# Convolution-kernel stage of a four-layer network: channels on the partitions instead of tokens

### What does this kernel compute?

```python
eh = _gelu(_ln(historical_data @ hist_W + hist_b, hist_ln_g, hist_ln_b))   # 16 x 1601 x 256, _ln over the 256 channels
aw = _gelu(eh @ ctx_W1 + ctx_b1) @ ctx_W2 + ctx_b2                         # 256 -> 64 -> 1
aw = jax.nn.softmax(aw, axis=1)                                           # over the 1601 tokens
cc = jnp.sum(eh * aw, axis=1)                                             # 16 x 256
kp = _gelu(_ln(cc @ kg_W1 + kg_b1, kg_ln_g, kg_ln_b)) @ kg_W2 + kg_b2
kernels = jax.nn.softmax(kp.reshape(B, H, K1 * K2), axis=-1)
```

### Which lines change?

Channels now lie on the partitions, as two halves of 128, and tokens run along the free axis, in four chunks of 400 or 401 for each batch. The mean is taken out of the weights and the bias beforehand (`hwc`, `hbc`), so the product is centred when it is made. ScalarE copies it out of PSUM with the bias, and GpSimd squares it. TensorE sums the squares over the channels: the second half of the channels accumulates on the first in a second round, and each chunk has its own group of 32 rows of PSUM. ScalarE takes the root and VectorE the reciprocal of all four chunks at once. TensorE spreads it over 128 partitions, VectorE multiplies, and ScalarE's Gelu applies gain and offset. The second product takes the result as it lies, two chunks in two groups of columns, with no transposes. The third repeats its one weight column 128 times, so that every partition holds the token's weight. VectorE makes the maximum and the two weighted sums over the tokens. The program has no loop: 79 steps are written out, and each engine handles different pairs of chunks in a step, by fixed lags. The removed lines are those of the listing above; of GpSimd's they are shown here too.

```diff
 def history_kernels_stage(nc, stage, A, R, taps):
...
+    CHUNKS = [(0, 400), (400, 400), (800, 400), (1200, 401)]
+    CW = 401
+    NCH, NPR = 4 * B, 2 * B
+    NEH = 5
     W = 2 * P + 2
...
+        x_ps = sc.ps("x_ps", [P, 2, 512])
+        r_ps = sc.ps("r_ps", [P, 2, 512])
+        var_ps = sc.ps("var_ps", [P, 512])
+        mix_ps = sc.ps("mix_ps", [P, 512])
+        aw_ps = sc.ps("aw_ps", [P, 2, 512])
...
+        NSTEP = NCH + 15
+        def chunk(n):
+            return CHUNKS[n % 4]
+        def pair_at(i, lag):
+            return (i - lag) // 2 if (i - lag) % 2 == 0 and 0 <= (i - lag) // 2 < NPR else None
+        def batch_at(i, lag):
+            return (i - lag) // 4 if (i - lag) % 4 == 0 and 0 <= (i - lag) // 4 < B else None
...
-                        g_rows = pre[u][0:rows, tiles[0]:tiles[-1] + 1, :]
-                        shape = [rows, len(tiles), C]
-                        nc.gpsimd.tensor_tensor(g_rows, g_rows, rstd[0:rows, u, tiles[0]:tiles[-1] + 1]
-                                                .unsqueeze(2).broadcast_to(shape), ALU.mult).then_inc(divided, 1)
-                        own_wait(pool, divided, b * NG + (g + 1), passed)
-                        nc.gpsimd.tensor_tensor(g_rows, g_rows, hbeta[0:rows, :].unsqueeze(1).broadcast_to(shape),
-                                                ALU.add).then_inc(normed, 1)
...
+            for n in range(NCH):
+                at, w = chunk(n)
+                b, k = n // 4, n % 4
+                x = eh[b % NEH][:, :, at:at + w]
+                pool.wait_ge(x_kept, 2 * n + 2)
+                if b >= 2 and k == 0:
+                    pool.wait_ge(var_full, b - 1)
+                nc.gpsimd.tensor_tensor(sq[b % 2][:, k, :, 0:w], x, x, ALU.mult).then_inc(squared, 1)
+            nc.gpsimd.memset(rows0[:, :, :], 0.0).then_inc(cleared, 1)
...
+            def first_product(n):
+                at, w = chunk(n)
+                b = n // 4
+                if n == 0:
+                    pe.wait_ge(first_loaded, 16)
+                elif n == 1:
+                    pe.wait_ge(c_loaded[0], 16)
+                elif n % 4 == 0:
+                    pe.wait_ge(c_loaded[b % 2], 16 * (b // 2 + 1))
+                for c in range(2):
+                    if n >= 1:
+                        pe.wait_ge(x_kept, 2 * (n - 1) + c + 1)
+                    nc.tensor.matmul(x_ps[:, c, 0:w], hwc[:, c * P:(c + 1) * P],
+                                     ctxT[b % 2][:, at:at + w], start=True, stop=True).then_inc(x_full, 1)
+            def variance(b):
+                pe.wait_ge(squared, 4 * b + 4)
+                if b >= 1:
+                    pe.wait_ge(rooted, b)
+                for c in range(2):
+                    for k in range(4):
+                        last = nc.tensor.matmul(var_ps[32 * k:32 * k + 32, 0:CW], ones[:, 0:32],
+                                                sq[b % 2][:, k, c, :], start=(c == 0), stop=(c == 1),
+                                                tile_position=(0, 32 * k))
+                last.then_inc(var_full, 1)
+            def spread_root(m):
+                b, j = m // 2, m % 2
+                pe.wait_ge(inverse, b + 1)
+                if m >= 1:
+                    pe.wait_ge(z_done, 2 * m)
+                for side in range(2):
+                    k = 2 * j + side
+                    part = slice(32 * k, 32 * k + 32)
+                    last = nc.tensor.matmul(r_ps[:, side, 0:chunk(k)[1]], sel[part, :],
+                                            rstd[b % 2][part, 0:chunk(k)[1]], start=True, stop=True,
+                                            tile_position=(32 * k, 0))
+                last.then_inc(spread, 1)
+            def mix(m):
+                b, j = m // 2, m % 2
+                pe.wait_ge(eh_done, 2 * m + 2)
+                if m >= 1:
+                    pe.wait_ge(h1_done, m)
+                w = chunk(2 * j + 1)[1]
+                for c in range(2):
+                    for side in range(2):
+                        at = chunk(2 * j + side)[0]
+                        last = nc.tensor.matmul(mix_ps[64 * side:64 * side + 64, 0:w], w1[:, c, :],
+                                                eh[b % NEH][:, c, at:at + w], start=(c == 0), stop=(c == 1),
+                                                tile_position=(0, 64 * side))
                 last.then_inc(mixed, 1)
+            def weigh(m):
+                pe.wait_ge(h1_done, m + 1)
+                if m >= 1:
+                    pe.wait_ge(aw_kept, 2 * m)
+                for side in range(2):
+                    w = chunk(2 * m + side)[1]
+                    half = slice(64 * side, 64 * side + 64)
+                    last = nc.tensor.matmul(aw_ps[:, side, 0:w], w2rep[half, :], h1[m % 2][half, 0:w],
+                                            start=True, stop=True, tile_position=(64 * side, 0))
+                last.then_inc(weighed, 1)
...
+            for i in range(NSTEP):
+                if i < NCH:
+                    first_product(i)
+                if pair_at(i, 8) is not None:
+                    spread_root(pair_at(i, 8))
+                if pair_at(i, 10) is not None:
+                    mix(pair_at(i, 10))
+                if pair_at(i, 11) is not None:
+                    weigh(pair_at(i, 11))
+                if batch_at(i, 5) is not None:
+                    variance(batch_at(i, 5))
...
+            def keep(n):
+                at, w = chunk(n)
+                b = n // 4
+                for c in range(2):
+                    act.wait_ge(x_full, 2 * n + c + 1)
+                    if b >= NEH and n % 4 == 0:
+                        act.wait_ge(pooled, 2 * (b - NEH) + c + 1)
+                    nc.scalar.activation(eh[b % NEH][:, c, at:at + w], x_ps[:, c, 0:w], ACT.Identity,
+                                         bias=hbc[:, c:c + 1]).then_inc(x_kept, 1)
+            def take_root(b):
+                act.wait_ge(var_full, b + 1)
+                if b >= 1:
+                    act.wait_ge(inverse, b)
+                nc.scalar.activation(sd[:, :], var_ps[:, 0:CW], ACT.Sqrt, bias=eps[:, 0:1]).then_inc(rooted, 1)
+            def gelu(m):
+                b, j = m // 2, m % 2
+                at, w = chunk(2 * j)[0], chunk(2 * j)[1] + chunk(2 * j + 1)[1]
+                act.wait_ge(z_done, 2 * m + 2)
+                for c in range(2):
+                    z = eh[b % NEH][:, c, at:at + w]
+                    nc.scalar.activation(z, z, ACT.Gelu, bias=hbeta[:, c:c + 1],
+                                         scale=hg[:, c:c + 1]).then_inc(eh_done, 1)
+            def mixed_gelu(m):
+                w = chunk(2 * m + 1)[1]
+                act.wait_ge(mixed, m + 1)
+                if m >= 2:
+                    act.wait_ge(weighed, m - 1)
+                nc.scalar.activation(h1[m % 2][:, 0:w], mix_ps[:, 0:w], ACT.Gelu, bias=b1[:, 0:1]).then_inc(h1_done, 1)
+            def exp(b):
+                act.wait_ge(negated, b + 1)
+                nc.scalar.activation(aw[b % 2][:, :], aw[b % 2][:, :], ACT.Exp, bias=negm[:, b % 2:b % 2 + 1],
+                                     accum_out=esum[:, b:b + 1]).then_inc(exped, 1)
+            for i in range(NSTEP):
+                if i < NCH:
+                    keep(i)
+                if pair_at(i, 9) is not None:
+                    gelu(pair_at(i, 9))
+                if pair_at(i, 10) is not None:
+                    mixed_gelu(pair_at(i, 10))
+                if batch_at(i, 6) is not None:
+                    take_root(batch_at(i, 6))
+                if batch_at(i, 14) is not None:
+                    exp(batch_at(i, 14))
...
+            def invert(b):
+                dve.wait_ge(rooted, b + 1)
+                if b >= 2:
+                    dve.wait_ge(spread, 2 * (b - 1))
+                nc.vector.reciprocal(rstd[b % 2][:, :], sd[:, :]).then_inc(inverse, 1)
+            def normalise(m):
+                b, j = m // 2, m % 2
+                dve.wait_ge(spread, m + 1)
+                for side in range(2):
+                    n = 2 * m + side
+                    at, w = chunk(n)
+                    dve.wait_ge(squared, n + 1)
+                    z = eh[b % NEH][:, :, at:at + w]
+                    nc.vector.tensor_tensor(z, z, r_ps[:, side, 0:w].unsqueeze(1).broadcast_to([P, 2, w]),
+                                            ALU.mult).then_inc(z_done, 1)
+            def keep_weights(m):
+                b, j = m // 2, m % 2
+                dve.wait_ge(weighed, m + 1)
+                if j == 0 and b >= 2:
+                    dve.wait_ge(pooled, 2 * (b - 1))
+                    dve.wait_ge(negated, b - 1)
+                for side in range(2):
+                    k = 2 * j + side
+                    at, w = chunk(k)
+                    nc.vector.tensor_tensor_reduce(
+                        out=aw[b % 2][:, at:at + w], in0=aw_ps[:, side, 0:w], in1=b2[:, 0:1].broadcast_to([P, w]),
```

(155 more changed lines are left out.)

200 lines of the change are left out of this document (46 added, 154 removed).

### What does the profiler show before the change?

How to read it: one execution, slowest core, us unless ns; L and a number is a source line. 1 busy time by engine, 2 the same in 40 slices (tenths; PEclk the granted TensorE clock), 3 DMA queues, 4 the chain that set the end, 5 groups by cost and what they waited for, 6 DMA issues and landing times. The chain is left out here.

```text
span 6207.0 us, 130164 instructions
## 1 busy us (share of the span) xinstructions
PE 4881.9 (79%) x48777; PEld 2796.5 (45%) x48904; DVE 3694.7 (60%) x10243; ACT 3051.9 (49%) x5808; POOL 1352.7 (22%) x912
## 2 busy tenths in 40 slices
PE   3899999975777559999994588471599999999956
PEld 1333333323444348898893556350133343333324
DVE  5888888837655444444442233313677777777738
ACT  1688888872333323333331334221166666666654
POOL 1111111102333210000003500213444344344112
PEclk6899999986767679999995799685599999999976
DMA  3444444300000042222221422022544544544200
GB/s 101 96 86 86 86 85 87 76 2 32 21 21 16 5 121 68 63 68 64 67 53 53 117 80 85 29 81 71 129 115 98 125 118 99 125 112 93 63 5 14
DMA packets 350359, 452.88 MB, mean 73 GB/s; under 512 B 31112, under 2 KB 269872, under 8 KB 349824
## 3 DMA queue, kind: packets, MB, share of 16 engines
q1 hardware_dynamic: 323984, 355.24, 24.2%
q0 software_dynamic: 25856, 90.29, 5.4%
HBM read 308.79 MB, written 124.05 MB: 70 GB/s over the span
## 5 line engine op out<-in xcount | busy, mean ns | idle before, releaser
L678 ACT ACTIVATE L_at_E<-L_at_ring 128x512 f32<-128x512 f32 (+1 forms) x3328 | 1805.5, 594 | 709.6 <-PE L_at_ring L834 666.7
L743 DVE CUSTOM_DVE_ANT_0 L_at_junk<-L_at_mx,L_at_MB 128x401 bf16<-128x401 f32 x2048 | 1059.1, 574 | 362.3 <-PE L_at_mx L890 320.5
L748 DVE TENSOR_REDUCE L_at_mpart<-L_at_mx 128x2 f32<-128x802 f32 x1024 | 967.7, 989 | 167.6 <-PE L_at_mx L884 160.0
L867 PE MATMUL L_at_o<-L_at_E,L_at_V 128*9 128x256 f32 x13312 | 1051.7, 388 | 9.7 <-issue 2.4
L2875 PE MATMUL L_at_c_ps<-L_at_band,L_at_A 128*128 128x129 f32 x6144 | 746.4, 278 | 21.6 <-issue 20.3
L2875 PEld LDWEIGHTS L_at_c_ps<-L_at_band,L_at_A 128*128 128x128 f32 x6144 | 718.6, 194 | 44.8 <-issue 24.2
L834 PE MATMUL L_at_ring<-L_at_QE,L_at_K 50*64 50x256 bf16 (+2 forms) x9728 | 679.7, 275 | 68.8 <-issue 23.7
L834 PEld LDWEIGHTS L_at_ring<-L_at_QE,L_at_K 50*64 50x64 bf16 (+2 forms) x9728 | 337.2, 105 | 475.9 <-ACT L_at_E L678 245.6
L3028 DVE CUSTOM_DVE_ANT_0 L_at_E<-L_at_c_ps,L_at_neg 128x256 f32<-128x256 f32 x512 | 197.1, 422 | 492.0 <-PE L_at_c_ps L2875 492.0
L890 PE MATMUL L_at_mx<-L_at_K,L_at_QE 48*64 48x401 bf16 x4096 | 426.0, 361 | 72.9 <-DMA L_at_QE<-L_qs 43.3
L2980 ACT ACTIVATE L_at_ET<-L_at_t_ps 128x512 f32<-128x512 f32 x256 | 152.9, 597 | 593.9 <-PE L_at_t_ps L2888 593.9
(11 more groups left out here) (444 smaller groups left out, 7132.0 us busy)
## 6 DMA issues: line engine op xcount, KB each, us to landing
L_ks<-L_at_kpart SPq DMA_DIRECT2D x192, 400.2 KB, 4.6
L_at_K<-L_ks SPq DMA_DIRECT2D x128, 600.4 KB, 10.1
L_at_band<-L_taps SPq DMA_DIRECT2D x128, 390.0 KB, 3.4
L_at_ctx<-in_ctxT_dram SPq DMA_DIRECT2D x32, 800.5 KB, 4.9
L_at_mask_in<-in_mask_dram POOLq DMA_DIRECT2D x32, 800.5 KB, 9.5
L_at_mask_in<-in_maskT_dram POOLq DMA_DIRECT2D x32, 768.0 KB, 7.6
L_hk_ctxT<-in_ctxT_dram SPq DMA_DIRECT2D x16, 800.5 KB, 4.3
L2a_at_ctxT<-in_ctxT_dram SPq DMA_DIRECT2D x16, 800.5 KB, 6.1
```

The source lines that it names most:

```text
L678: nc.scalar.activation(E[slot % NE_BUF][0:rows, g, :, :], bank(slot, "s", g)[0:rows, :].rearrange("p (e q) -> p e q", e=2), ACT.Exp, scale ...
L743: nc.vector.tensor_tensor_reduce(out=junk[:, 2 * (k % 2) + g, :], in0=mx_ps[k % 2][:, g, 0:CH], in1=MB[1 - s.u][:, qt, at:at + CH], scale= ...
L748: nc.vector.tensor_reduce(mpart[:, p // HALF, :, col, j], mx_ps[k % 2][:, :, 0:CH], axis=AX.X, op=ALU.max).then_inc(top_done, 1)
L867: last = nc.tensor.matmul(o_ps[32 * k:32 * k + HD + 1, 0:S], V[u][0:rows, t, 4 * quad + k, :], E[slot % NE_BUF][0:rows, k % 2, k // 2, :], ...
```

### How long did it take before?

| | |
|---|---|
| median of 3 runs | 6189.59 us |
| lowest, highest | 6183.92, 6220.34 us |
| the profiled execution, device time | 6208.54 us |
| span of its trace | 6207.0 us |
| mean granted TensorE clock, whole span | 0.86 |
| busy, whole span | PE 79%, DVE 60%, ACT 49%, POOL 22% |
| first add of the stage's bias begins | 1450.9 us |
| its last Gelu of `pre` begins | 2089.9 us |

### Faster or slower?

Change in run time: -5.3%.

| | before | after |
|---|---|---|
| median (each beside runs of the kernel before on the same chip) | 6195.52 us (4 runs) | 5869.23 us (4 runs) |
| ratio to before | 1 | 0.9465, 95% interval 0.9431 to 0.9500 |
| the profiled execution's span | 6207.0 us | 5870.8 us |
| first instruction of the stage, of the next stage's VectorE work | 1437.2, 2142.8 us | 1437.6, 1816.4 us |
| mean time for one batch, from the first to the twelfth exponential | 41.3 us | 20.4 us |

The kernel is 326 us faster by the medians, inside the range and 31 us more than forecast. From the stage's first instruction to the next stage's first statistic it took 705.6 us and now takes 378.8, so nearly all of the span's 336 us went here. The time for one batch is taken mid-stage, from the starts of the first and the twelfth exponential: (1974.9 - 1521.1) / 11 before and (1724.2 - 1499.6) / 11 after.

The account below looks back on a forecast made before the run. No engine was taken to fill the old batch, held up between VectorE's subtraction and GpSimd; 16 new batches of 20 us (320) plus 40 for filling and draining replace 655 with 360, so 6189.6 becomes about 5890 us, range 5830 to 5980.

Parts of the forecast that it names:

- take the old stage as measured, build the new one from prices: Whole stage: old time read from the trace, new batch summed per engine from measured instruction prices; 655 becomes 360 us.
- about 655 us for the old stage: Old stage, first bias add at 1450.9 us to last Gelu at 2089.9 plus short tail; 41 us for each batch.
- 20 us for a new batch: New stage: TensorE 19, ScalarE 14.5, VectorE 14 us; with engines waiting for each other, 20 us, 320 in all.
- 40 for filling and draining: New stage: 40 us added to the batches' 320 for filling and draining the 15 extra steps.
- the wrong reason: Old batch: no engine fills it; VectorE's mean subtraction, up to 2.6 us where 0.48 is usual, seems held up beside GpSimd.
- all waiting: New batch: each engine waits for another within a step, so 20 us taken where TensorE's sum is 19.
- TensorE was forecast at 19 us: New batch on TensorE: first product 7.8 us, variance 3.3, spreading with second and third product 7.7; sum 19.
- The variance in four groups of columns: New batch on TensorE: 3,208 columns at 1.04 ns, four groups working together, 3.3 us.
- Pairs: New batch on TensorE: spreading, second and third product, 6,404 columns in pairs at half the plain price, 7.7 us.
- ScalarE was forecast at 14.5 us: New batch on ScalarE: copies 4.2, Gelus 4.5, root and exponential 2.0, three table loads of 1.28; 14.5 us.
- the instruction with bias and scale from a column of SBUF: New batch on ScalarE: copies 4.2 us and Gelus 4.5, priced from 403 ns for 256 elements and 1042 for 1024.
- The table loads: New batch on ScalarE: three table loads of 1.28 us each.

### Why was the prediction right in size and wrong in its reason?

**The main cause.** The larger part of the gain comes from one instruction that the change removes from GpSimd: the all-reduce of the maximum over the partitions, once for each batch. With it alone replaced by a copy of one column, the old kernel took 6005.6 us in place of 6217.4 (ratio 0.9646, 0.9615 to 0.9677; the whole change has 0.9465). That is 212 us by the medians, 220 by the ratio and 194 between the profiled executions, where the whole change gave 326, 333 and 336. The profile shows 0.38 us for the instruction, but from its data to GpSimd's next pass 13.4 us went by, in the chain from subtraction over last pass, last Gelu and root to the next batch's subtraction, and without it a batch took 28.5 us in place of 41.3. TensorE's granted clock rose with that, from 0.74 to 0.87 mid-stage, and what this alone gave is not separated. Put back into the changed kernel with nothing waiting for it, the all-reduce took 13.0 us of GpSimd again and cost no measurable time, as GpSimd then worked 6.1 us in 20.4.

**The rest.** Between the old kernel without the all-reduce and the changed kernel lie 142 us of the profiled executions (136 by the medians, 113 by the ratios). A batch took 28.5 us there, in which TensorE worked 24.7 (87%), and takes 20.4 now, in which it works 16.6 (81%): 8.1 x 16 = 130 us. Clearing the output rows, 10.4 us and 2.6 of idle time before it, left the end of the chain: 13 us. Together that is 143 us. That TensorE's work set the batch of 28.5 us is argued from its busy share, and what each of its products saved was not tried.

**The step that held: take the old stage as measured, build the new one from prices.** The prediction took about 655 us for the old stage, 20 us for a new batch and 40 for filling and draining. From the old stage's first bias add to its last partial sum 660 us passed (1450.9 to 2110.5), and from the new one's first product to the end of its last sum 345 (1452.2 to 1797.5). Since the old side was read off the trace whole, the wrong reason for it cost the sum nothing. The new batch of 20.4 us came out near 20 partly by luck: TensorE was to work 19 of it and works 16.6, and it stands still 3.8 us for ScalarE, where the sum had left 1 us for all waiting. Filling and draining took 345 - 16 x 20.4 = 19 us and not 40, and the 13 us of clearing the rows had been left out. These two, 21 and 13 us, are a little more than the 31 us by which the gain exceeded the forecast.

**The step that fell: why the old batch took so long.** The prediction said that VectorE's subtraction of the mean seemed held up beside GpSimd. It was held up: up to 2.6 us for 256 elements, 12.7 us for 13 of them, and at most 0.5 us each with GpSimd's passes cut to 8 channels. The Trainium skill, "GPSIMD Engine Reference", section 1, names this contention: GpSimd shares its SBUF interfaces with VectorE and contends with VectorE instructions that have two SBUF inputs. The trace agrees; VectorE's bias adds, with one input from PSUM, stayed between 402 and 693 ns in the same stretch. But it did not set the time: with the all-reduce gone, cutting the passes as well changed the ratio to the kernel before only from 0.9646 to 0.9636, with overlapping intervals. What it would give with the all-reduce in place was not tried. The row that pointed to the cause stood in the trace before. These are two rows of the waits of the kernel before, from 1490 to 2060 us (waiting line, releaser: us in total, times, longest):

```profile
POOL L_hk_amax L2373 <- issue: 147.2, 13, 14.4
...
POOL L_hk_pre L2365 <- issue: 97.1, 14, 7.5
```

GpSimd stood idle ahead of 13 all-reduces and of 14 passes behind them with no releaser, while the 16 all-reduces together were busy 6.1 us. The first figure holds some waiting for the maximum too: in one batch GpSimd was free at 1624.3 us, the maximum was there at 1626.7, and the all-reduce began at 1632.9.

**TensorE was forecast at 19 us for a batch and took 17.2 over the whole stage.** The variance in four groups of columns was priced at 1.04 ns a column, from the old products with one output row, and took 24.9 us for 51,328 columns, 0.49. The clock was 0.88, not the 0.74 of the old stage. Pairs went the other way in one place: spreading the root took 39.2 us for 25,616 columns, 1.53 ns, where 1.21 was assumed.

**ScalarE was forecast at 14.5 us and took 16.0.** The step that was mis-sized is the instruction with bias and scale from a column of SBUF: copies of 400 columns with a bias took 594 ns where 0.52 us was assumed, and Gelus of 800 with scale and bias 1043 ns where 0.86 was, as long as the old Gelu of 1024 without them. The table loads were right at 1283 ns, as the Trainium skill has them ("ScalarE activation tables: per-element evaluation and per-set limits", section "What a function is on this engine"). With the root and the exponential replaced by the identity, and so without the loads, the changed kernel took 5806.5 us in place of 5869.2: what held the new batch, the next paragraph shows.

**ScalarE's block also costs TensorE its clock.** One batch of the changed kernel (one of 21.4 us; the batches alternate between 19.6 and 21.4), ScalarE and then TensorE in order of time, and windows over the same stretch (granted clock in the third figure from the end):

```profile
1598.05 1.28 ACT L2466 ACT_TABLE_LOAD   x1
1599.35 0.60 ACT L2466 ACTIVATE L_hk_sd<-L_hk_var_ps,L_hk_eps 128x401 f32<-128x401 f32 x1
1599.96 1.28 ACT L2486 ACT_TABLE_LOAD   x1
1601.26 1.63 ACT L2486 ACTIVATE L_hk_aw<-L_hk_aw,L_hk_negm 128x1601 f32<-128x1601 f32 x1
```
```profile
1603.60 1.85 PE L2370 MATMUL L_hk_x_ps<-L_hk_ctxT,L_hk_hwc 128*128 128x400 f32 x4 [3.80 <-ACT L_hk_eh L2459]
...
1607.31 2.94 PE L2406 MATMUL L_hk_mix_ps<-L_hk_eh,L_hk_w 128*64 128x401 f32 x8 [0.23 <-ACT L_hk_eh L2474]
...
1617.19 1.56 PE L2406 MATMUL L_hk_mix_ps<-L_hk_eh,L_hk_w 128*64 128x400 f32 x8
```
```profile
1599.80:1603.60 3.80, 0.01 (x2) 0.03 (x1) 3.65 (x5) 3.77 (x6) 0.00 (x0) 1.00 0.64 218
1603.60:1607.00 3.40, 3.40 (x8) 1.15 (x8) 0.00 (x0) 3.37 (x4) 1.52 (x1) 0.67 0.00 0
1607.00:1610.20 3.20, 2.97 (x11) 0.79 (x9) 1.89 (x2) 1.22 (x3) 1.52 (x1) 0.50 0.00 0
...
1614.00:1619.30 5.30, 5.30 (x30) 2.06 (x23) 4.43 (x8) 2.70 (x5) 2.24 (x2) 1.00 0.01 3
```

While ScalarE takes the root, the exponential and two loads, TensorE stands still for 3.8 us, because its first product waits for ScalarE's copy. Behind that the clock falls to 1.2 GHz (0.50), and the second product takes 2.94 us where it takes 1.56 at 2.4 GHz, with ScalarE waiting for it in turn. So neither engine fills the batch: TensorE's 16.6 us of work and the 3.8 of standing still make its 20.4. In the kernel without root and exponential the clock stayed at 1.00 mid-stage and a batch took 16.4 us, 14.2 of them TensorE's work.

**Who adds the squares of the two halves of the channels.** It moved nothing that can be measured: with GpSimd adding them in place of TensorE's second round the kernel took 5865.4 us, where the changed kernel took 5869.2, and a batch 20.4 us in both.

### What carries over to other kernels?

When an engine stands idle with no releaser on both sides of one short instruction, add that idle time to the instruction and see whether the result or the engine's next work lies in the chain: 0.38 us shown was 13 us spent, and some 200 us of this kernel. A contention that shows in the durations need not be what ends the stage; take the suspect away and look at the total. When the work is laid out anew, price each instruction with its bias and scale operands, and see which engine's block makes TensorE wait: here the clock fell behind a gap of 3.8 us.

### What did the hardware show that was not expected?

- An all-reduce over the partitions on GpSimd, of which the profile shows 0.38 us, took 13.2 to 14.1 us from its data to the next pass in the 12 batches of the old kernel's loop, and 12.9 to 14.3 from the pass before to the next one when it was put back into the changed kernel. Some 6 us lie before it and 7 behind. In two of the old kernel's batches outside the loop, whose data came 8.3 and 15.7 us after GpSimd's last pass, it began 0.13 us after them, so that the first 6 us did not show; in the loop data that came 8.1 us after the pass still had to wait 6.0. Why, no run shows.
- ScalarE took longer where bias and scale came from columns of SBUF: 512 columns copied out of PSUM without them took 0.59 to 0.60 us, 400 with a bias column 0.594, a Gelu of 512 with a bias column 0.68, and one of 800 with bias and scale columns 1.043, against 1.042 for 1024 without them.
- Four products with 32 output columns each, in the four groups of columns, ran at 0.49 ns for each column of the moving operand, against 2.30 for products with all 128 (117.7 us for 51,232 columns) in the same stage, at mixed clocks. At a clock of 1.00, in the run without root and exponential, it was 1.56 us for 3,208 columns against 1.61 for 800.
